# Dropping the projection between two graph convolutions and multiplying by the weight inside the second

**Trace summary.** How to read it: one execution, slowest core, us unless ns; L and a number is a source line. 1 busy time by engine, 2 the same in 40 slices (tenths; PEclk the granted TensorE clock), 3 DMA queues, 4 the chain that set the end, 5 groups by cost and what they waited for, 6 DMA issues and landing times. The chain is left out here.

```text
span 3002.9 us, 43756 instructions
## 1 busy us (share of the span) xinstructions
PE 2088.5 (70%) x9295; PEld 1617.9 (54%) x9296; DVE 1662.8 (55%) x5814; ACT 574.1 (19%) x2000; POOL 2085.2 (69%) x2166
## 2 busy tenths in 40 slices
PE   3766666476666668995567777646676766999983
PEld 1555544454455555664355555535555555777762
DVE  6554434754344343225666666676566566566668
ACT  2000000200000031222455555540000003322210
POOL 5777777377777767777677777577777772677770
PEclk9988888788888858997788888878888897999996
DMA  5333333443333332324444544334454443222113
GB/s 165 104 105 104 105 105 105 136 124 105 105 105 104 104 129 69 118 91 78 137 132 130 132 130 132 94 83 132 130 132 130 132 130 109 68 61 62 35 23 113
DMA packets 175240, 321.77 MB, mean 107 GB/s; under 512 B 47748, under 2 KB 116930, under 8 KB 174762
## 3 DMA queue, kind: packets, MB, share of 16 engines
q0 software_dynamic: 94816, 217.12, 27.9%
q1 hardware_dynamic: 75684, 95.53, 10.1%
q10 hardware_dynamic: 4646, 8.09, 0.9%
HBM read 286.59 MB, written 34.00 MB: 107 GB/s over the span
## 5 line engine op out<-in xcount | busy, mean ns | idle before, releaser
L488 POOL DMA_INDIRECT c_G<-support,src_t x784 | 752.7, 960 | 306.2 <-issue 238.3
L488 POOL DMA_INDIRECT t_G<-atable,src_t x784 | 753.0, 961 | 249.6 <-issue 238.3
L1089 PE MATMUL ps<-c_G,c_S 128*128 x2240 | 614.9, 439 | 345.3 <-SPq L472 236.6
L1089 PEld LDWEIGHTS ps<-c_G,c_S 128*128 128x128 f32 x2240 | 489.2, 223 | 470.8 <-issue 388.4
L2074 POOL DMA_INDIRECT la_G<-gtable,last_lst x280 | 273.4, 976 | 149.4 <-issue 85.0
L1405 PE MATMUL ps<-t_G,t_S 128*128 x1120 | 315.2, 441 | 73.2 <-DVE t_S L1326 73.2
L1405 PE MATMUL ps<-t_M,t_S 128*128 128x260 f32 x1120 | 329.8, 457 | 39.2 <-DVE t_M L1348 28.5
L1045 DVE TENSOR_SCALAR c_S<-iota,c_dw 128x128 f32 x1120 | 306.3, 365 | 42.8 <-DVE c_dw L1042 42.8
L986 POOL DMA_INDIRECT fsorted<-rec,put x256 | 253.9, 992 | 83.0 <-issue 80.0
L1405 PEld LDWEIGHTS ps<-t_G,t_S 128*128 128x128 f32 x1120 | 241.8, 222 | 119.2 <-issue 78.2
L1405 PEld LDWEIGHTS ps<-t_M,t_S 128*128 128x128 f32 x1120 | 250.7, 230 | 90.6 <-issue 43.3
(11 more groups left out here) (382 smaller groups left out, 2440.8 us busy)
## 6 DMA issues: line engine op xcount, KB each, us to landing
t_rows<-drows SPq DMA_DIRECT2D x112, 224.0 KB, 3.4
ew<-in_L_ffn_w_dram SPq DMA_DIRECT2D x16, 1024.0 KB
c_G<-support,src_t POOLq DMA_INDIRECT x784, 2.8
t_G<-atable,src_t POOLq DMA_INDIRECT x784
la_rows<-frows SPq DMA_DIRECT2D x20, 448.0 KB, 3.7
support<-ACC SPq DMA_DIRECT2D x9, 640.0 KB, 3.8
ymix<-la_ys SPq DMA_DIRECT2D x8, 640.0 KB, 3.7
la_G<-gtable,last_lst POOLq DMA_INDIRECT x280
```

Of the source, the lines that this page charges most:

```text
L488: pool.indirect_dma_start(out=G[:, b % DEPTH, j, :], out_offset=None, in_=table[:, :], in_offset=bass.IndirectOffsetOnAxis(ap=m.src[:, b, ...
L1089: ins = pe.matmul(m.ps[:, p, 0:D], S[:, p, j, :], G[:, ds(b[p] % DEPTH, 1), j, :], start=(j == 0), stop=(j == B - 1))
```

**Timings so far.**

| | us |
|---|---|
| time, median of 3 | 3003.88 |
| the profiled execution: time, span | 3004.68, 3002.9 |
| busy: TensorE (PE), VectorE (DVE), ScalarE (ACT), GpSimd (POOL) | 2088.5, 1662.8, 574.1, 2085.2 |
| first convolution: first gather | 30.45 |
| `project`: first instruction of TensorE, last store issued from | 538.94, 563.59 |
| second convolution: first gather, first matmul, last addition | 570.29, 605.81, 1069.22 |

**Reference program.**

```python
def _graph_conv(x, W, edge_src, edge_dst, edge_weight, n_nodes):
    support = x @ W
    msg = support[edge_src] * edge_weight[:, None]
    return jax.ops.segment_sum(msg, edge_dst, num_segments=n_nodes)
...
h = _graph_conv(features, W1, edge_src, edge_dst, edge_weight, n)
out = _graph_conv(h, W2, edge_src, edge_dst, edge_weight, n)
```

**Change tried.** The stage between the convolutions goes. The second convolution now first stores the sums of the first, as they are, as its table. The sums of each visit are copied by ScalarE out of the bank, turned by TensorE (two transposes), copied by ScalarE again, multiplied by W1·W2 (`w`) one visit behind, and then added to the tile by VectorE. The running sums move from the old stage to the start of the second convolution, one tile after the other, through two banks of PSUM; each tile starts its own sum, so the offsets are formed without a scan.

```diff
-                project(nc, m, "p1", "acc", m.W["c1"], D, table=m.support[1], order=order)
-                convolve(nc, m, "c1", m.support[1], lambda f, S: (PlaceEdges(f, order), LaterNeeds(f, A)), m.XX)
+                convolve_weighted(nc, m, "c1", m.support[1], m.W["c1"], lambda f: (RunningSums(f, order), PlaceEdges(f, order), LaterNeeds(f, A)), m.XX)
...
-        step(v.tensor_tensor_scan(tot[:], m.ones[:, 0:T], cnt[:], -1.0, ALU.mult, ALU.add))
-        step(v.tensor_scalar(tot[:], tot[:], 2.0, None, ALU.add))
+        step(v.tensor_scalar(tot[:], cnt[:], 1.0, None, ALU.add))
...
-    step(v.tensor_tensor_scan(run, m.ones[:, 0:1].broadcast_to([P, T * ECOL]), hot.rearrange("p t c -> p (t c)"), 0.0, ALU.mult, ALU.add))
-    step(v.tensor_tensor(run3, run3, spread(off[:], wide), ALU.add))
-    step(v.tensor_tensor(run3, run3, hot, ALU.mult))
+class RunningSums:
...
+        for t in range(T):
+            step(v.tensor_tensor_scan(run, one, hot[:, t, :], 0.0, ALU.mult, ALU.add))
+            step(v.scalar_tensor_tensor(out=out[:, t, :], in0=run, scalar=off[:, t:t + 1], in1=hot[:, t, :], op0=ALU.add, op1=ALU.mult))
...
+def convolve_weighted(nc, m, name, table, w, extra, into):
...
+            @block.sync
+            def _(sp):
+                for i in range(TURNS):
+                    sp.dma_start(table.rearrange("(t p) c -> p t c", p=P)[:, U * i:U * i + U, :],
+                                 m.ACC[:, U * i:U * i + U, 0:D]).then_inc(s_tab, 16)
+                sp.wait_ge(s_tab, 16 * TURNS)
+                follow(sp, m, s_rows, s_ready, s_mm, 1, s_free)
+
+            @block.gpsimd
+            def _(pool):
+                pool.wait_ge(s_tab, 16 * TURNS)
+                gather_rows(pool, m, G, table, s_rows, s_free)
...
+            def _(act):
+                for x in beside:
+                    x.load(act, m)
...
+                def out_of_bank(n, p):
+                    act.wait_ge(s_mm, n + 2)
+                    act.copy(sums[:, p, :], m.ps[:, p, 0:D]).then_inc(s_sums, 1)
...
+                def turn(n, p):
+                    act.wait_ge(s_tr, n + 1)
+                    act.copy(turned[:, p, :, :], m.ps[:, 2 + p, 0:2 * P].rearrange("p (k n) -> p k n", k=2)).then_inc(s_turned, 1)
...
+                def add(n, p, t):
+                    v.wait_ge(s_w, n + 3)
+                    v.wait_ge(s_add, n + 2)
+                    v.tensor_tensor(into[:, ds(t, 1), 0:D], into[:, ds(t, 1), 0:D],
+                                    m.ps[:, 4 + p:5 + p, 0:D], ALU.add).then_inc(s_add, 1)
...
+                with v.Fori(1, turns) as i:
+                    t, b = visit_turn(nc, v, m, i)
+                    place(2 * i, 0, t[1], b[0])
+                    add(2 * i - 2, 0, first_of(i - 1))
+                    place(2 * i + 1, 1, t[2], b[1])
+                    add(2 * i - 1, 1, t[0])
...
+                def turn(n, p):
+                    pe.wait_ge(s_sums, n + 1)
+                    for k in range(2):
+                        ins = pe.transpose(m.ps[:, 2 + p, k * P:(k + 1) * P], sums[:, p, k * P:(k + 1) * P], m.ident[:])
+                    ins.then_inc(s_tr, 1)
+
+                def weigh(n, p):
+                    pe.wait_ge(s_turned, n + 1)
+                    pe.wait_ge(s_add, n + 1)
+                    for k in range(2):
+                        ins = pe.matmul(m.ps[:, 4 + p, 0:D], turned[:, p, k, :], w[:, k, :], start=(k == 0), stop=(k == 1))
+                    ins.then_inc(s_w, 1)
...
+                with pe.Fori(1, turns) as i:
+                    t, b = visit_turn(nc, pe, m, i)
+                    sum_up(2 * i, 0, b[0])
+                    weigh(2 * i - 1, 1)
+                    turn(2 * i, 0)
+                    sum_up(2 * i + 1, 1, b[1])
+                    weigh(2 * i, 0)
+                    turn(2 * i + 1, 1)
+                weigh(2 * turns - 1, 1)
```

More of the change, by code:

```diff
@@ L147, in alloc_edges, with project @@
         m.W[k] = sb(f"W_{k}", [P, 2, n])
-def project(nc, m, name, kind, w, cols, heads=0, table=None, first=None, gat=0, bias=None, scales=(), puts=None, on_act=0, order=None, fetch=None):
+def project(nc, m, name, kind, w, cols, heads=0, table=None, first=None, gat=0, bias=None, scales=(), puts=None, on_act=0, fetch=None):
     full = cols + heads
@@ L298, in scaled @@
                                         ALU.subtract, ALU.mult).then_inc(s_xs, 1)
-                if order is not None:
-                    running_sums(v, m, order, step)
                 if norm and first in ("attention", "combine"):
@@ L905, in tensor, with __init__, sync, scalar @@
         pe.matmul(m.ps[:, 7, 64:64 + T], m.ones[:], self.o.cnt[:], start=True, stop=True).then_inc(self.s_sum, 1)
[L908 to L913, removed]
-    step(v.tensor_tensor_scan(run, m.ones[:, 0:1].broadcast_to([P, T * ECOL]), hot.rearrange("p t c -> p (t c)"), 0.0, ALU.mult, ALU.add))
-    step(v.tensor_tensor(run3, run3, spread(off[:], wide), ALU.add))
-    step(v.tensor_tensor(run3, run3, hot, ALU.mult))
+class RunningSums:
+    def __init__(self, f, o):
+        self.o = o
+        self.s_v = f.sem("rv")
+    def sync(self, sp, m):
+        pass
+    def scalar(self, act, m):
+        pass
+    def gpsimd(self, pool, m):
+        pass
+    def load(self, eng, m):
+        pass
+    def vector(self, v, m):
+        step = Steps(v, self.s_v)
+        hot, off = self.o.hot, self.o.off
+        out = m.XN[:].rearrange("p t c -> p (t c)").rearrange("p (t c) -> p t c", t=T)
+        one = m.ps[:, 6, 0:ECOL]
+        run = m.ps[:, 7, 0:ECOL]
+        step(v.memset(one, 1.0))
+        for t in range(T):
+            step(v.tensor_tensor_scan(run, one, hot[:, t, :], 0.0, ALU.mult, ALU.add))
+            step(v.scalar_tensor_tensor(out=out[:, t, :], in0=run, scalar=off[:, t:t + 1], in1=hot[:, t, :], op0=ALU.add, op1=ALU.mult))
+    def tensor(self, pe, m):
+        pass
 def tile_numbers(v, m, f, step):
@@ L1093, in _, with place, first_of, sum_up @@
                         x.tensor(pe, m)
+def convolve_weighted(nc, m, name, table, w, extra, into):
+    with Phase(nc, name) as f:
+        G = f.sb("G", [P, DEPTH, B, D])
+        dw = f.sb("dw", [P, 2, 2, B])
+        S = f.sb("S", [P, 2, B, P])
+        sums = f.sb("sums", [P, 2, D])
+        turned = f.sb("turned", [P, 2, 2, P])
+        s_tab = f.sem("tab")
+        s_rows = [f.sem(f"rows{q}") for q in range(DEPTH)]
+        s_ready = f.sem("ready")
+        s_free = f.sem("free")
+        s_dw = f.sem("dw")
+        s_S = f.sem("S")
+        s_mm = f.sem("mm")
+        s_sums = f.sem("sums")
+        s_tr = f.sem("tr")
+        s_turned = f.sem("turned")
+        s_w = f.sem("w")
+        s_add = f.sem("add")
+        beside = extra(f)
+        with nc.Block(no_gpsimd_drain=True) as block:
+            @block.sync
[9 more added lines that the diff above has]
+                gather_rows(pool, m, G, table, s_rows, s_free)
+            @block.scalar
+            def _(act):
[7 more added lines that the diff above has]
+                    act.copy(turned[:, p, :, :], m.ps[:, 2 + p, 0:2 * P].rearrange("p (k n) -> p k n", k=2)).then_inc(s_turned, 1)
+                turns = visit_turns(act, m)
+                out_of_bank(0, 0)
+                turn(0, 0)
+                out_of_bank(1, 1)
+                turn(1, 1)
+                with act.Fori(1, turns) as i:
+                    for p in range(2):
+                        out_of_bank(2 * i + p, p)
+                        turn(2 * i + p, p)
+            @block.vector
+            def _(v):
+                for x in beside:
+                    x.vector(v, m)
+                v.sem_inc(s_add, 2)
+                def place(n, p, t, b):
+                    if n is not p:
+                        v.wait_ge(s_mm, n)
+                        v.wait_ge(s_S, n - 1)
+                    v.tensor_copy(dw[:, p, :, :], m.dw[:, ds(b, 1), :, :].rearrange("p o a j -> p (o a) j")).then_inc(s_dw, 1)
+                    v.wait_ge(s_dw, n + 1)
+                    for j in range(B):
+                        ins = v.tensor_scalar(S[:, p, j, :], m.iota[:, ds(P * t, P)], dw[:, p, 0, j:j + 1],
+                                              dw[:, p, 1, j:j + 1], ALU.is_equal, ALU.mult)
+                    ins.then_inc(s_S, 1)
+                def add(n, p, t):
[3 more added lines that the diff above has]
+                                    m.ps[:, 4 + p:5 + p, 0:D], ALU.add).then_inc(s_add, 1)
+                def first_of(i):
+                    return visit_turn(nc, v, m, i)[0][1]
+                t, b = visit_turn(nc, v, m, 0)
+                place(0, 0, t[1], b[0])
+                place(1, 1, t[2], b[1])
+                turns = visit_turns(v, m)
+                with v.Fori(1, turns) as i:
[4 more added lines that the diff above has]
+                    add(2 * i - 1, 1, t[0])
+                last = nc.s_assert_within(v.snap(turns - 1), NBLK // 2 - 1, NBLK * T // 2,
```

(26 more changed lines are left out.)

**Outcome.** Change in run time: -0.39%.

The changed kernel takes 2992.23 us (median of 6 runs, 2990.42 to 2996.98) against 3003.68 us for the kernel before (median of 6): a ratio of 0.9961, 95% interval 0.9948 to 0.9974, or 11.5 us less.

A forecast was written before the change was run, and what follows sets the result against it. GpSimd's gathers were taken to bound the second convolution. A first gather 15.7 us earlier and a tail 2.5 us longer sum to -13.2 us: 2990.5 us, range 2983 to 2999; faster 0.86, same 0.06, slower 0.08.

The forecast's parts named there:

- the first gather 15.7 us earlier: Start of the second convolution: five bare stores replace the projection, so the first gather comes at 554.6 us instead of 570.3.
- 2.5 us more behind the last one: Behind the second convolution's last rows: one copy, transposes, copy and product more, estimated at 2.5 us.
- The main cause: Second convolution: GpSimd's gathers set the time, about 1.26 us each, some 494 us for 392.
- The stores: Before the second convolution's gathers: five bare stores of the sums take 15.0 us, as five equal stores did in the opening.
- TensorE's slack: Second convolution's visits: 3.84 + 1.41 plus about 0.4 us is 5.65 us against 6.18 of gathers, so TensorE still waits.
- The strongest way to slower: Second convolution: copies and VectorE's additions bring a visit to 6.5 us, TensorE bounds, 3057 us; slower overall 0.08.
- The running sums and the ring: VectorE's start: 25 tiles take 28 us, first matmul stays near 603 us; buffers for 49 gathers (62 us) cover the lead.
- The clock: TensorE's sums in the second convolution: 614.9 / 160 = 3.84 us for each of 80 visits, 307 us in all.

**Why the prediction was right.**

The forecast was 2990.5 us, 13.2 us less, from two terms: the first gather 15.7 us earlier, and 2.5 us more behind the last one. Measured were 2992.23 us, 11.5 us less.

**The main cause.** The second convolution runs at the pace of GpSimd's gathers, before and after, and without the projection in front of it the gathers start earlier. From the first convolution's last addition to the first gather passed 32.5 us before and 15.7 us after; the gathers then took 492.5 and 493.7 us, with 0.3 us between any two. When the table was merely stored a second time, so that the first gather came 10.8 us later, the stage ended 9.3 us later although TensorE began its visits at the same point as in the changed kernel; the time rose from 0.9961 to 0.9993 of the kernel before. So the lead is where the gain lies.

**The stores.** The forecast took 15.0 us from the opening, where five equal stores landed in that time. Here they took 14.2 us, counted from the issue at 536.56 to the 0.3 us before the first gather at 551.10. With that and 0.3 us instead of 0.6 to the first gather, the lead shrank by 16.8 us rather than 15.7. The same five stores repeated took 10.8 us, so the opening's figure was an upper bound; there the stores also waited for ScalarE to form their rows.

**TensorE's slack.** The step said that 3.84 us of sums, 1.41 of product and 0.4 of an open copy, 5.65 us a visit, fit into 6.18 us of gathers. The direction held, and the size was pessimistic: where TensorE does not wait for rows, two visits take 10.28 us, 5.14 each. But 6.18 was the wrong figure to compare with. TensorE starts late (at 604.5 us, 53 us behind the first gather) and has to make that up: from there to the end of its last sums at 1051.7 us are 447.2 us, so by estimate it becomes the bound at about 5.6 us a visit. By the forecast's own figures, 80 visits of 5.65 us from 603 us would have lasted until 1055 us, some 6 us behind the last gather that it expected (554.6 + 494), and TensorE would have set the end. That the gathers set it is owed to visits that came out shorter than forecast (their sums took 3.28 us at the full clock, not 3.84), and in this the forecast had luck.

TensorE had made up its late start by about 835 us. From there on seven of its waits for rows (on the queue of SyncE, SPq) lasted 2.9 us or more, and before it none was longer than 1.8 us. Two of the seven:

```profile
835.69 4.97 PE L1233 MATMUL ps<-c_G,c_S 128*128 x14 [2.92 <-SPq L470]
...
862.19 5.62 PE L1233 MATMUL ps<-c_G,c_S 128*128 x14 [4.48 <-SPq L470]
```

With each product formed twice, two visits took 11.06 us, 5.53 each. The end still followed the last gather, and the gathers took 492.0 us, but TensorE had caught up with them only near 1004 us. The strongest way to slower, a TensorE at 6.5 us a visit, did not come, and the room left was about half a microsecond a visit.

**The price of the product.** The tail behind the last gather grew from 6.9 to 10.3 us. With the product left out and all else of the change kept, it was 6.9 again, with the lead unchanged and the gathers at 492.1 us. The forecast's 2.5 us was 0.9 too small: it left out that the last sums also stand behind the product and the transposes of the visit before them, and begin 3.7 us behind the last gather instead of 2.9. So the lead came out 1.1 us better than forecast and the tail 0.9 us worse; that the two misses nearly cancel is luck.

**The running sums and the ring.** The step had VectorE need 28 us for the 25 tiles, end about where the old second convolution began, and a ring of 49 gathers cover its start. A tile took 1.25 us (0.70 for the scan, 0.48 for the product with its mask, and gaps), 31 us in all against 27.2 us for the old passes over everything at once (13.49 + 6.83 + 6.83). In return the work behind them no longer waits for the barrier at the end of the projection, where VectorE had stood 3.5 us. TensorE's first visit came 69.0 us after the end of the first convolution, where it was 68.0 before; the 1.3 us by which it is earlier in the trace come from the first convolution, which ended 2.4 us earlier there. But the cover was thin. The first visit ended at 609.3 us, and the first gather that needs the place it frees ran at 613.6: 4 us of room. With VectorE held up by another 15 us, GpSimd stood for 12.6 us and the stage grew by 10.3. So the forecast was right with little to spare, and by these numbers a still earlier first gather would bring at most about 4 us as long as VectorE starts where it does (that was not tried).

**The clock.** The forecast used the mean 3.84 us of sums, which already mixes both levels of TensorE's clock. Windows of the two traces (stretch, its length, TensorE busy and instructions, granted clock as a share of 2.4 GHz, DMA share, GB/s), before and then changed:

```profile
720.00:830.00 110.00, 67.54 (x248) 0.84 0.36 104
```

```profile
720.00:830.00 110.00, 91.41 (x427) 1.00 0.36 104
```

With the products between the sums TensorE is busy 91 of 110 us instead of 68, and the granted clock stays at 2.4 GHz, where it had fallen to 1.2 in part of the stretch before. The Trainium skill, "TensorE: Matmul & The Clock Gate", Part 1, states that the throttled state is the default and that activity releases it; this trace agrees, 1.00 against 0.84. From 830 to 1040 us, where TensorE waits for rows again, the difference is smaller, 0.92 against 0.85. Over the whole convolution the same sums took 279.4 us of TensorE instead of 309.0 (the group of the second convolution in the kernel before):

```profile
L1089 PE MATMUL ps<-c_G,c_S 128*128 x1120 | 309.0, 440 | 193.4 <-SPq L472 128.0 <-DVE c_S L1045 65.4
```

With each product formed twice they took 263.7 us. So of the 112.8 us that products and transposes added (82.2 + 30.6), 29.6 came back. None of it shows in the time, since the gathers set the end; it widened the slack.

**What stays open.** The gathers took 1.2 us longer in the changed kernel than before, and 492.0 to 492.2 us in three of the kernels built on it; that is put down to spread between executions, and with one trace of each kernel it is not shown. Whether the 2.4 us by which the first convolution ended earlier in one trace are anything was not settled, and the other traces (535.0 to 537.2 us) speak against it.

**What to carry to other kernels.**

Between two stages that are each paced by the same queue, ask how long that queue stands still, and move work out of the gap into the stage as long as the other engines have slack there: the price is then only the longer chain behind the last transfer, here 3.4 us for 16.8. Slack is read where an engine does not wait (two visits in 10.28 us), not from its busy share over the stage, and it is compared with the time that a late start leaves (5.14 against about 5.6 us a visit here), not with the pace of the queue (6.18). And an earlier producer leans on the buffer that covers a late consumer, so work out when the ring fills and when its first place comes back, here 613.6 and 609.3 us.

**What the runs showed of the hardware that was not expected.**

The work added to TensorE in the second convolution paid back a quarter of itself (29.6 of 112.8 us), with a granted clock of 1.00 from 720 to 830 us, where it was 0.84 before.

The scan took 13.49 us for 6400 columns (2.1 ns each), twice the 6.83 us of an addition over the same columns. In short pieces through PSUM it took more per column, 0.70 us for 256 (2.7 ns each); which of the two made the difference was not tried apart.
